# Bias of k and v put into the PSUM banks ahead of the products, with three banks in turn

## What was changed

ScalarE copies the rows with both biases (128x512) into a PSUM bank before a tile's products, which then all add to what is there; VectorE does it for the first three tiles. The bias product, the selector, the column of ones, and the later sum for v's bias are gone. The tiles of a block use tok_ps0, tok_ps1, kv_ps, tok_ps0; VectorE clears kv_ps before k^T v is gathered in it. Attention's two halves swap their banks. The 7 + 4 warming products into kv_ps become 12 products that touch the three banks.

```diff
-        VW = G + 2
+        VW = G
...
+        kv_bank = tok_ps[0], tok_ps[1], kv_ps, tok_ps[0]
...
-            return o_ring[h if c < TAIL else i % 3]
+            return o_ring[1 - h if c < TAIL else i % 3]
...
+            def seed(u, t):
+                if t == 0 and u > LAG:
+                    act.wait_ge(z_ready, T * (u - LAG - 1) + 4)
+                elif t == 1 and u > LAG:
+                    act.wait_ge(z_ready, T * (u - LAG - 1) + 2)
+                elif t == 2:
+                    act.wait_ge(kv_read, 4 * u)
+                else:
+                    done = T * (u - 1) + (4, 2)[t] if t < 2 else T * u + 1
+                    act.wait_ge(k_ready, done)
+                    act.wait_ge(v_ready, done)
+                nc.scalar.activation(kv_bank[t][:], rows[:], ACT.Copy).then_inc(seeded, 1)
...
-            nc.scalar.activation(bk_pair[:], b_k, ACT.Copy).then_inc(bk_hi_ready, 1)
-            nc.scalar.activation(sel[:], sel_in, ACT.Copy).then_inc(sel_ready, 1)
...
             keep_kv(0, 0)
+            seed(0, 3)
...
             keep_rot(0)
+            for t in range(3):
+                seed(1, t)
             split_mix(slice(0, 2), 1.0)
...
                 scale_xk(g, 0)
+                seed(a, 3)
                 keep_kv(a, 1)
...
+                if s + 1 < U:
+                    for t in range(3):
+                        seed(s + 1, t)
...
+            def clear_kv(u):
+                dve.wait_ge(k_ready, T * u + 3)
+                dve.wait_ge(v_ready, T * u + 3)
+                nc.vector.memset(kv_ps[:, 0:2 * C * VW], 0.0).then_inc(kv_cleared, 1)
...
-                    for i in range(2 * C):
-                        ins = nc.vector.scalar_tensor_tensor(acc[:, i, 0:G], b_v[:, i // 2], acc[:, i, G:G + 1], acc[:, i, 0:G],
-                                                             ALU.mult, ALU.add)
-                    ins.then_inc(kv_biased, 1)
-                    dve.wait_ge(kv_biased, n + 1)
...
-            nc.vector.tensor_tensor(bk_pair[32:64], b_k[32:64], bk_pair[32:64].bitcast(F32), ALU.subtract).then_inc(bk_ready, 1)
+            dve.wait_ge(warmed, 1)
+            dve.wait_ge(rows_loaded, 16)
+            for t in range(3):
+                nc.vector.tensor_copy(kv_bank[t][:], rows[:]).then_inc(seeded, 1)
             low_xn(0, 1, first)
...
                 rotate_k(a, 2)
+                clear_kv(a)
...
-                nc.tensor.matmul(tok_ps[t % 2][:, 0:D], sel[:], bk_pair[:], start=False, stop=True, skip_group_check=True
-                                 ).then_inc(kv_proj, 1)
...
-                wait(pe, kv_read, 4 * u)
+                pe.wait_ge(kv_cleared, u + 1)
...
-            def keep_warm(n):
-                for i in range(n):
-                    nc.tensor.matmul(kv_ps[:, i % 4 * P:(i % 4 + 1) * P], ident, ident, start=True, stop=True)
+            def touch_tok():
+                for t in range(3):
+                    for i in range(4):
+                        ins = nc.tensor.matmul(kv_bank[t][:, i * P:(i + 1) * P], ident, ident, start=i == 0, stop=True,
+                                               skip_group_check=True)
+                ins.then_inc(warmed, 1)
...
-                    if t < 2:
-                        wait(pe, z_ready, T * done_c(u))
-                    wait(pe, k_ready, T * u + t - 1)
-                    wait(pe, v_ready, T * u + t - 1)
+                    pe.wait_ge(seeded, T * u + t + 1)
                     proj_kv(u, t)
...
-            keep_warm(7)
+            touch_tok()
             turn_xn(0, (0, 1))
-            keep_warm(4)
             turn_xn(0, (2, 3))
...
-                        pe.wait_ge(k_ready, T * a + 3 + h)
-                        pe.wait_ge(v_ready, T * a + 3 + h)
+                        pe.wait_ge(k_ready, T * a + 2 + 2 * h)
+                        pe.wait_ge(v_ready, T * a + 2 + 2 * h)
                         attend(c, h)
```

More of the change, by code:

```diff
@@ L66, in lrpe_block_kernel @@
         theta_bc = const[:, C_THETA:C_THETA + D]
-        rows = sb("rows", [P, P + D + C * G])
-        sel_in, b_k = rows[:, 0:P], rows[:, P:P + D]
-        b_v = rows[:, P + D:P + D + C * G].rearrange("p (c e) -> p c e", c=C)
+        rows = sb("rows", [P, 2 * D])
         w_hi, w_lo = sb("w_hi", [P, C, 4 * D], F32R), sb("w_lo", [P, C, 4 * D], F32R)
@@ L95, in lrpe_block_kernel @@
         kv_turn = sb("kv_turn", [P, 2, C, P])
-        sel, bk_pair = sb("sel", [P, P], F32R), sb("bk_pair", [P, D], F32R)
         turn = sb("turn", [P, 3, C, NBLK])
@@ L167, in lrpe_block_kernel @@
         mix_hi_ready, mix_lo_ready = sem("mix_hi_ready"), sem("mix_lo_ready")
-        sel_ready, bk_hi_ready, bk_ready = sem("sel_ready"), sem("bk_hi_ready"), sem("bk_ready")
+        warmed, seeded, kv_cleared = sem("warmed"), sem("seeded"), sem("kv_cleared")
         angle_step, rot_ready = sem("angle_step"), sem("rot_ready")
@@ L177, in lrpe_block_kernel @@
         u_proj, u_ready = sem("u_proj"), sem("u_ready")
-        kv_done, kv_read, kv_added, kv_biased, kv_bd_ready = (
-            sem(n) for n in ("kv_done", "kv_read", "kv_added", "kv_biased", "kv_bd_ready"))
+        kv_done, kv_read, kv_bd_ready = sem("kv_done"), sem("kv_read"), sem("kv_bd_ready")
         kv_scaled, kv_turned = sem("kv_scaled"), sem("kv_turned")
@@ L250, in _ @@
             nc.gpsimd.memset(half_pi[:], float(np.float32(np.pi / 2))).then_inc(zeroed, 1)
-            nc.gpsimd.memset(v_sb[:, :, :, G:VW], 1.0).then_inc(zeroed, 1)
             nc.gpsimd.memset(xn_t[:, 0, :, 0:1], 0.0).then_inc(carried, 1)
             nc.gpsimd.memset(kv_bd[:], 0.0).then_inc(zeroed, 1)
-            pool.wait_ge(zeroed, 4)
+            pool.wait_ge(zeroed, 3)
             def rstd_x(u, part, at):
@@ L333, in keep_kv @@
                 wait(act, k_rot_ready, T * u + t - 3)
-                nc.scalar.activation(k_sb[:, t], tok_ps[t % 2][:, 0:D], ACT.Silu).then_inc(k_ready, 1)
+                nc.scalar.activation(k_sb[:, t], kv_bank[t][:, 0:D], ACT.Silu).then_inc(k_ready, 1)
                 wait(act, kv_done, u)
-                nc.scalar.activation(v_sb[:, t, :, 0:G], tok_ps[t % 2][:, D:2 * D].rearrange("p (j e) -> p j e", e=G),
+                nc.scalar.activation(v_sb[:, t, :, 0:G], kv_bank[t][:, D:2 * D].rearrange("p (j e) -> p j e", e=G),
                                      ACT.Copy).then_inc(v_ready, 1)
+            def seed(u, t):
[10 more added lines that the diff above has]
+                nc.scalar.activation(kv_bank[t][:], rows[:], ACT.Copy).then_inc(seeded, 1)
             def keep_q(u, j):
@@ L659, in add_kv @@
                 dve.wait_ge(kv_done, u + 1)
-                src = kv_out[:, :, 0:G + 1]
-                acc = kv_acc[:, :, 0:G + 1]
+                src, acc = kv_out, kv_acc[:]
                 if p == 0:
@@ L773, in _ @@
                                     ).then_inc(w_lo_ready, 1)
-            dve.wait_ge(bk_hi_ready, 1)
-            nc.vector.tensor_tensor(bk_pair[32:64], b_k[32:64], bk_pair[32:64].bitcast(F32), ALU.subtract).then_inc(bk_ready, 1)
+            dve.wait_ge(warmed, 1)
+            dve.wait_ge(rows_loaded, 16)
+            for t in range(3):
+                nc.vector.tensor_copy(kv_bank[t][:], rows[:]).then_inc(seeded, 1)
             low_xn(0, 1, first)
@@ L793, in _ @@
                 rotate_k(0, t)
+            clear_kv(0)
             low_xn(1, 3, whole)
@@ L930, in proj_kv @@
                     for xp, wp in TERMS:
-                        nc.tensor.matmul(tok_ps[t % 2][:], x_parts[xp][:, c, t * P:(t + 1) * P],
-                                         w_parts[wp][:, c, K0:K0 + 2 * D], start=c == 0 and (xp, wp) == (0, 0), stop=False,
-                                         skip_group_check=True)
-                nc.tensor.matmul(tok_ps[t % 2][:, 0:D], sel[:], bk_pair[:], start=False, stop=True, skip_group_check=True
-                                 ).then_inc(kv_proj, 1)
+                        ins = nc.tensor.matmul(kv_bank[t][:], x_parts[xp][:, c, t * P:(t + 1) * P],
+                                               w_parts[wp][:, c, K0:K0 + 2 * D], start=False, stop=c == C - 1 and xp == 1,
+                                               skip_group_check=True)
+                ins.then_inc(kv_proj, 1)
             def proj_qu(ps, w0, done):
@@ L979, in gather_kv @@
                                 d0 = c * P + h * G
-                                ins = nc.tensor.matmul(kv_out[h * G:(h + 1) * G, 2 * c + s, 0:G + 1], k_rot[:, t, s, d0:d0 + G],
-                                                       v_sb[:, t, BLOCKS * c + h, 0:G + 1], start=t == 0 and c == 0 and s == 0,
+                                ins = nc.tensor.matmul(kv_out[h * G:(h + 1) * G, 2 * c + s], k_rot[:, t, s, d0:d0 + G],
+                                                       v_sb[:, t, BLOCKS * c + h], start=False,
                                                        stop=t == T - 1, skip_group_check=True)
@@ L995, in attend @@
```

(9 more changed lines are left out.)

## The program it belongs to

```
qkvu = xn @ Wqkvu.T + bqkvu
q, k, v, u = split(qkvu, 4)
q, k = silu(q), silu(k)
q, k = lrpe(q), lrpe(k)          # [t * cos(theta * n), t * sin(theta * n)]
out = einsum('bhmn,bhne->bhme', einsum('bhmd,bhnd->bhmn', q, k), v)
out = u * (layernorm(out) * ln_w + ln_b)
out = out @ Wout.T + bout
```

## The kernel as it stood

| what | before |
|---|---|
| median of 3 runs, us | 269.62 (269.28 to 270.1) |
| the profiled execution: time / span, us | 269.79 / 268.0 |
| PE busy, share | 92% |
| DVE busy, share | 78% |
| ACT busy, share | 71% |
| POOL busy, share | 17% |
| bias products (L934), number and drawn length | 32, 280 ns |
| PE waits for x_in, in the whole span, us | 4.0 |

### One profiled run, no edit

How to read it: one execution, slowest core, us unless ns; L and a number is a source line. 1 busy time by engine, 2 the same in 40 slices (tenths; PEclk the granted TensorE clock), 3 DMA queues, 4 the chain that set the end, 5 groups by cost and what they waited for, 6 DMA issues and landing times.

```text
span 268.0 us, 6018 instructions
## 1 busy us (share of the span) xinstructions
PE 247.1 (92%) x2246; PEld 203.5 (76%) x2246; DVE 208.5 (78%) x477; ACT 191.4 (71%) x347; POOL 45.4 (17%) x73
## 2 busy tenths in 40 slices
PE   2799789999999999999999999999999979899974
PEld 2678667787887778987898868987898859778853
DVE  2796798776886779787868797787768789979775
ACT  2678889749938965899188945899177971977570
POOL 1301220030030003310304012210104004333010
PEclk9999999999999999999999999999999999999999
DMA  6620102022104200320332006000420001610212
GB/s 213 248 76 10 72 4 78 2 37 57 67 0 78 81 5 10 71 78 2 56 103 79 4 0 160 0 2 2 68 91 1 4 0 78 159 78 1 81 78 78
DMA packets 4492, 15.51 MB, mean 58 GB/s; under 512 B 496, under 2 KB 752, under 8 KB 4336
## 3 DMA queue, kind: packets, MB, share of 16 engines
q1 hardware_dynamic: 3168, 11.01, 11.0%
q0 software_dynamic: 1008, 3.67, 8.3%
q10 hardware_dynamic: 288, 0.45, 0.8%
HBM read 10.94 MB, written 4.19 MB: 56 GB/s over the span
## 4 chain that ended last, share of the span: by engine, by line
PE 62%; ACT 17%; DVE 10%; issue 6%; POOL 2%; DMA 2%; ACTq 0%; POOLq 0%
PE ch_ps L947 23%; PE tok_ps L931 14%; PE tok_ps L994 8%; PE ch_ps L940 7%; ACT x_in L313 4%; PE kv_ps L980 2%; PE turn_ps L919 2%; ACT z_th L400 2%; PE turn_ps L1005 2%; DMA x_in<-x_tm 2%; ACT q_aff L407 1%; DVE stats L571 1%; ACT xn_t L322 1%; PE tok_ps L934 1%; DVE xn_lo L753 1%
## 5 line engine op out<-in xcount | busy, mean ns | idle before, releaser
L334 ACT ACTIVATE k_sb<-tok_ps 128x256 f32<-128x256 f32 x32 | 12.3, 384 | 34.8 <-PE tok_ps L934 34.6
L267 POOL TENSOR_TENSOR rstd<-ve,neg_half 128x2 f32<-128x2 f32 x16 | 18.0, 1122 | 74.5 <-DVE nmr L599 74.4
L259 POOL TENSOR_TENSOR rstd<-ve,neg_half 128x4 f32<-128x4 f32 (+1 forms) x9 | 9.6, 1064 | 117.8 <-DVE nmr L583 117.8
L648 DVE TENSOR_TENSOR k_rot<-k_sb,rot 128x512 f32<-128x512 f32 x32 | 21.6, 688 | 8.4 <-ACT k_sb L334 8.4
L940 PE MATMUL ch_ps<-xn_hi,w_hi 128*128 128x512 f32 x64 | 26.2, 409 | 0.6 <-DVE w_lo L783 0.6
L931 PE MATMUL tok_ps<-w_hi,xn_hi 128*128 128x512 f32 x64 | 25.5, 399 | 0.0
L931 PE MATMUL tok_ps<-w_hi,xn_lo 128*128 128x512 f32 x64 | 25.4, 396 | 0.0
L931 PE MATMUL tok_ps<-w_lo,xn_hi 128*128 128x512 f32 x64 | 25.3, 395 | 0.0
L940 PE MATMUL ch_ps<-xn_hi,w_lo 128*128 128x512 f32 x64 | 25.3, 395 | 0.0
L940 PE MATMUL ch_ps<-xn_lo,w_hi 128*128 128x512 f32 x64 | 25.3, 395 | 0.0
L400 ACT ACTIVATE z_th<-tok_ps,nmr,rstd 128x256 f32<-128x256 f32 x28 | 14.3, 568 | 12.7 <-POOL nmr L269 12.7
(11 more groups left out here) (131 smaller groups left out, 670.9 us busy)
## 6 DMA issues: line engine op xcount, KB each, us to landing
x_in<-x_tm SPq DMA_DIRECT2D x7, 512.0 KB, 3.3
y<-x_cm POOLq DMA_DIRECT2D x7, 512.0 KB, 5.5
out<-y SPq DMA_DIRECT2D x7, 512.0 KB, 4.3
q_rot<-w_qkvu SPq DMA_DIRECT2D x2, 512.0 KB, 6.3
q_rot<-w_mix SPq DMA_DIRECT2D x1, 1024.0 KB, 8.7
x_in<-x_tm SPq DMA_DIRECT2D x2, 256.0 KB, 4.5
y<-x_cm SPq DMA_DIRECT2D x1, 512.0 KB, 3.5
out<-y SPq DMA_DIRECT2D x2, 256.0 KB, 2.0
```

What stands on the lines that cost most here:

```text
L267: nc.gpsimd.tensor_tensor(rstd2[:, at], ve2[:, at], neg_half[:, at], ALU.pow).then_inc(rstd2_ready, 1)
L334: nc.scalar.activation(k_sb[:, t], tok_ps[t % 2][:, 0:D], ACT.Silu).then_inc(k_ready, 1)
L648: nc.vector.tensor_tensor(k_rot[:, t], k_sb[:, t].unsqueeze(1).to_broadcast([P, 2, D]), rot[:, :, t], ALU.mult).then_inc(k_rot_ready, 1)
```

## Forecast, written ahead of the run

TensorE was taken to bound the kernel's middle, ScalarE and VectorE its two ends. Gains of 2.9 us less costs of 2.6 us left 0.3 us in favour: 269.3 us, between 267.2 and 271.0.

## Timing with the edit

New time over old: 1.0063, so slower.

| | before | after |
|---|---|---|
| median, us (lowest to highest of 16 runs each, same chip) | 269.64 (269.28 to 271.64) | 271.94 (270.41 to 273.60) |
| profiled execution: time / span, us | 269.79 / 268.0 | 271.34 / 269.5 |
| mean granted TensorE clock of the profiled span | 0.999 | 0.987 |
| PE / DVE / ACT busy, share | 92 / 78 / 71% | 92 / 78 / 76% |
| sum of PE's waits for x_in, us | 4.0 | 4.8 |

The ratio of the times is 1.0063, with a 95% interval of 1.0038 to 1.0088: slower by about 0.6%. The means of the 16 runs, 271.84 and 270.14 us, give the same ratio; the medians lie further apart (1.0085), because five runs of the kernel before took 270.95 to 271.64 us and count in its mean. Ratios here leave out a run over 1.5% above the fastest of its kernel (one, of 273.25 us, in the first experiment).

What follows compares the result with a forecast made beforehand.

Steps and rivals of the forecast that it cites:

- The gain of the bias products: 32 products off TensorE, 0.48 us a block: nothing in blocks 0 and 1, 0.2 us each in 2 and 3, 0.4 in 4 to 7.
- a gather over 32 columns instead of 33: Gathering k^T v over one column fewer gains perhaps 0.2 us.
- The bias sums ahead of kv_bd: VectorE loses these sums, for which TensorE waits 0.5 us; gain 0.7 us with what follows.
- The two costs: Longer warming before the first projection, 1.2 us, and block 1's late bank fills, about 1.4 us lasting; 2.6 us together.
- The start: Ten more warming instructions at 0.13 us each end near 9.8 us, against transposes at 8.60: 1.2 us later to first projection.
- Block 1's wait: Banks filled behind ScalarE's rotation copy move block 1's projection from 29.3 to about 30.9: 1.6 us, about 1.4 staying.
- The hope that the fill hides: First-block filling may hide in a TensorE gap that the trace calls issue; the time then comes out near 267.5 us.
- The sum of the order: Gains of 2.9 us against costs of 2.6 us over the whole kernel: 0.3 us in favour, 269.3 us.
- a rival at the start: TensorE idles some two us before the first projection, first products run at half pace: about 271 us; no chance of its own.

Runs made afterwards that it cites:

- the first experiment: The changed kernel with its 12 warming products split, 8 ahead of the first transposes and 4 between their two groups; 269.75 us median, ratio to before 0.9974.

## Afterwards

### Why the prediction was wrong

The forecast was 269.3 us (267.2 to 271.0), a wash with a lean to faster; measured were 271.94 us against 269.64, ratio 1.0063 (1.0038 to 1.0088).

**The main cause of the outcome.** The change opens two pauses on TensorE before block 1 that eat nearly all of its gain, and TensorE then runs its last products at half the clock, which turns the small rest into a loss. The pauses: the first projection starts 1.68 us later, as twelve warming products stand ahead of the first transposes instead of seven, and block 1's projection waits 1.7 us for a bank that ScalarE fills behind its copy of the rotation; at block 1's projection the changed kernel is 3.46 us behind. By the last twelve products it has won them back and is 0.47 us ahead. From there to the last VectorE instruction it then takes 1.19 us more, as the last products run at half the clock, and the last stores land 0.8 us later, so the profiled execution ends 1.5 us behind. With both pauses removed, the warming split 8 and 4 and two of block 1's fills put ahead of that copy, the last twelve products start 2.92 us sooner than in the changed kernel (258.30 against 261.22), and the kernel took 269.10 us against 271.52 for the kernel before beside it, ratio 0.9925 (0.9897 to 0.9952). From 1.0063 to 0.9925 is 1.4%, 3.7 us: that is what the placement of these two things cost, with what the clock adds to it (the two ratios are from different sets of runs). The arithmetic of the change itself, biases from ScalarE in place of a product, is a gain.

**The gain of the bias products: right in kind, too small.** The forecast priced a bias product at 0.12 us, the distance to the next product and not its drawn 0.28, and so at 0.48 us a block. With the bias products alone taken out of the kernel before (k's bias left out of the computation), it gained 0.48 us a block. The forecast counted only 0.2 us for blocks 2 and 3, because TensorE waits there for x_in and ScalarE has a fill more, and 0.4 for the later ones. Measured: the lag was 3.11, 2.62 and 2.13 us at the projections of blocks 2, 3 and 4, so 0.49 each. ScalarE's chain there starts from the projection; in the kernel before it waited 0.25 us for TensorE ahead of each of the last three tiles' copies, 0.75 us in all, and the fill of 0.60 us has room in those waits. The 0.2 us that the forecast gave to a gather over 32 columns instead of 33 did not show: the gather's 128 products in step 3 take 1.22 us to the next product before, and 1.23 after.

**The bias sums ahead of kv_bd (the block-diagonal copy of k^T v that attention multiplies by): right.** Forecast 0.7 us; from block 7's projection (+0.61) to kv_bd (-0.66) the changed kernel wins 1.27 us, of which 0.48 are block 7's bias products, so 0.79 on VectorE. Of these, 0.60 are left at the last twelve products (-0.47).

**The two costs: right in kind, both mis-sized.** The start was put at 1.2 us and cost 1.68. Ten further warming instructions were priced at 0.13 us, but took 0.21: nearly all 24 ran at the slow pace of the first ones, until 10.3. With the twelve warming products alone put into the kernel before, the start was 1.46 us late. Block 1's wait was put at 1.6 us, of which 1.4 stay: the lag grew by 1.78 us to block 1's projection and by 1.43 to block 2's. The hope that the fill hides in the pause of 1.1 us without a visible release (near 30 us) failed: that pause ends at 30.36, before ScalarE's copy of the rotation begins at 31.11, and the wait for the bank comes on top of it.

**The sum of the order came out near, partly by luck.** The terms gave 2.9 us of gains and 2.6 of costs, 0.3 us in favour. At the last twelve products the costs were 3.11 us (1.68 and 1.43) and the gains 3.58, 0.47 us in favour: both sides were too small by 0.5 to 0.7 us, and the errors cancel.

**The step that failed: the sum took TensorE's clock as whole.** A fall of the clock stood beside the forecast only, as a rival at the start that would give 271 us, with 0.27 on slower in all. The fall at the start does come: behind a pause of 2.34 us the first seven products of the first projection run at 1.2 GHz. All four profiles with this pause show it, that of the kernel before with only the longer warming among them; the four with a pause of 1.3 to 1.4 us there don't. But it costs next to nothing in the changed kernel: the lag at block 1 less that at block 0 is 1.78 us, of which 1.70 are the wait for the bank, since block 0 saved its bias products (0.48 us) and no longer waited 0.58 us for a weight split. With the warming split, at the full clock, that stretch took 19.05 us instead of 19.09.

What costs is the fall at the end, which the forecast didn't see at all. In the profiled execution the lead of 0.47 us turns into 1.5 us behind after the last pause: the last six products run at or near half the clock (1.2 us), and the span ends 3.3 us after the last VectorE instruction has ended (269.5 - 266.22) where it was 2.5 (268.0 - 265.50). The pause ahead of them, 1.92 us, is the same in both kernels. With this pause filled by idle products in the changed kernel, the last products kept the full clock, the end came 2.5 us after VectorE, and the ratio was 1.0000 (0.9972 to 1.0028).

How often it falls: all 16 runs of the changed kernel have a mean clock of 0.983 to 0.991, while the kernel before, in its 23 runs on the chip of the kernels with both pauses removed and with the last pause filled, has 0.998 or more in 11 (269.60 to 270.41 us) and 0.992 to 0.994 in 12 (271.52 to 272.05 us). So the kernel before too has executions with such a fall, and they are 1.7 us longer. For the changed kernel's median run (clock 0.985 to 0.986, lower than the 0.987 of the profiled one) it is an inference that it has more low stretches than the two profiled. A third place, block 1's projection behind its 1.7 us wait, was seen in the kernel with the filled last pause, and cost 1.56 us there until block 2. Why the same pause of 1.92 us is followed by a fall in one kernel and not in the other isn't settled by these runs: it was in all four profiles of kernels with the change that have this pause, and in none of the three without the change, one execution each.

### What to carry to other kernels

A product taken off a full TensorE is worth the distance to the next one, 0.12 us here against the 0.28 drawn, and it is kept only if what replaces it is ready before TensorE asks: look at the first use of each new fill, not at the steady state. Warming products belong into the pauses, not ahead of the first real work. On a kernel that TensorE bounds, a new pause of 1.7 to 2.3 us, as here, is to be priced twice, as a wait and as products at half the clock behind it. The second price depends on what paces the stretch behind the pause: next to nothing in block 0, 1.56 us in block 1, 2.0 us at the end with the stores. The mean clock of every run is to be read beside its time.

### What the runs showed of the hardware that was not expected

- Pauses of TensorE of 1.70, 1.92 and 2.34 us were each followed by products at half the clock. For 1.70 and 1.92 us this also failed to happen: 1.70 in the changed kernel and in the one with the warming split, 1.92 in the kernel before, without its bias products and with the longer warming.
- How many warming instructions ran at the slow pace (0.21 us instead of 0.11) differed: nearly all 24 in the changed kernel (until 10.3 us), about 18 (until 8.8 us) in the one with earlier fills, whose instructions up to there are the same. The record of the granted clock shows 1.00 in this stretch, so only the pace tells it. The Trainium skill, "TensorE: Matmul & The Clock Gate", Part 1, says of slow products at a kernel's start that their number varies from run to run; the two counts agree with it.
- A ScalarE copy of 128x512 from SBUF into a PSUM bank took 0.60 us, VectorE's 0.68 us (x3 at the start).
- The end of the span came 2.5 us after the last VectorE instruction had ended in the executions whose last products kept the clock (kernel before, bias products out, longer warming, last pause filled), and 3.1 to 3.3 us after it in the four where they ran at half (changed kernel, split warming, earlier fills, both). The last two stores of 256 KB took 2.0 us from issue to landing in the first four and 2.3 to 2.4 us in the second; the cause stays open.
- TensorE paused for 1.1 to 1.5 us near 29 us in every kernel here (in two parts in one of them) without a release that the profile shows, and once for 0.78 us in the middle of step 3's gather (the kernel with earlier fills, at 95.97).
